# Cross-attention and a mixture of experts: values and denominators in one product, turned by 32x32 blocks on VectorE

### What does this kernel compute?

```python
def xattn(query, kv_source, w_q, w_k, w_v, w_o):       # 16 heads of 8
    q = (query @ w_q.T).reshape(B, T_q, N_HEADS, HEAD_DIM)
    k = (kv_source @ w_k.T).reshape(B, T_kv, N_HEADS, HEAD_DIM)
    v = (kv_source @ w_v.T).reshape(B, T_kv, N_HEADS, HEAD_DIM)
    attn = softmax(einsum('bqhd,bkhd->bhqk', q, k) * HEAD_DIM ** -0.5)
    out = einsum('bhqk,bkhd->bqhd', attn, v).reshape(B, T_q, D_MODEL)
    return out @ w_o.T

def ffn(x, Wr, Wg, Wu, Wd, Sg, Su, Sd, expert_bias):   # 8 experts of 64, 2 used; shared one of 128
    logits = xf @ Wr + expert_bias
    top_v, top_i = top_k(logits, 2)
    rw = zeros_like(logits).at[arange(T)[:, None], top_i].set(softmax(top_v))
    gate, up = einsum('td,edf->tef', xf, Wg), einsum('td,edf->tef', xf, Wu)
    eo = einsum('tef,efd->ted', silu(gate) * up, Wd)
    return einsum('te,ted->td', rw, eo) + silu(xf @ Sg) * (xf @ Su) @ Sd

x = x + tanh(g_xattn[0]) * xattn(layernorm(x), ctx_1024, w_q, w_k, w_v, w_o)
x = x + tanh(g_ffn[0]) * ffn(layernorm(x), Wr, Wg, Wu, Wd, Sg, Su, Sd, expert_bias)
```

### Which lines change?

A product of a pair of heads has its 16 rows of values and 2 rows of denominators together, since two columns of ones stand beside the values in `vx`; the products with blocks of ones are gone. The result lies by feature, with the queries in the columns. VectorE turns it by 32x32 blocks (`values_turned`), so that queries lie on partitions, takes the reciprocal of 16 columns, multiplies, and turns the result back into `oT`. `down` of tile s - 5 stands ahead of the transposes in step s, where `down` of tile s - 4 ended the step. The lists of all engines are in a new order; the core of the steps is shown, the first and last steps are cut.

```diff
-        vx = sbuf("vx", [P, 2, SEQS * QUADS, 2, 48])
...
         pT = sbuf("pT", [P, PAIRS, P])
-        rden = sbuf("rden", [P, P])
+        pv = sbuf("pv", [P, PAIRS, 32])
+        rden = sbuf("rden", [P, PAIRS, 2])
+        attn = sbuf("attn", [P, PAIRS, 2, HD])
         oT = sbuf("oT", [P, P])
...
         Q, K, V = (ps_qkv[:, P * i:P * (i + 1)] for i in range(3))
-        O, Y2, Y1, D = (ps_o[:, P * i:P * (i + 1)] for i in range(4))
+
+
+        PV = ps_o[:, 0:2 * P].rearrange("p (b k c i) -> p b c k i", b=SEQS, k=2, c=2)
+        Y2, Y1 = ps_o[:, 2 * P:3 * P], ps_o[:, 3 * P:4 * P]
...
-        def v_window(slot, b, pair):
-            c = pair % 2
-            return vx[:, slot, QUADS * b + pair // 2, :, :].rearrange("p c w -> p (c w)")[:, 32 * c:32 * c + 32]
...
             for s in range(4, 13):
+                second_norm(s - 3)
+                copy_values(s)
                 copy_second_norm(s - 3)
                 copy_keys(s + 1)
+                copy_queries(s + 1)
+                tanh(s - 3, 0)
                 exponentials(s, 0)
-                tanh(s - 3, 0)
                 exponentials(s, 1)
-                copy_queries(s + 1)
+                top_ratio(s - 3)
+                copy_probs(s, 0)
                 copy_products(s - 4, 0)
+                copy_probs(s, 1)
                 copy_products(s - 4, 1)
-                copy_probs(s, 0)
-                copy_probs(s, 1)
-                top_ratio(s - 3)
                 tanh(s - 3, 1)
-                second_norm(s - 2)
-                copy_values(s + 1)
...
             for s in range(4, 13):
                 top_picks(s - 4)
                 router_weights(s - 4)
+                masked_keys(pool, s + 1)
                 weigh(pool, s - 4, 0)
                 weigh(pool, s - 4, 1)
                 second_inverse_root(s - 2)
-                masked_keys(pool, s + 1)
                 top_share(s - 3)
...
             dve.memset(vx[:], 0.0).then_inc(vx_zeroed, 1)
+            dve.wait_ge(vx_zeroed, 1)
+            for h2 in range(2):
+                ones = dve.memset(vx[SEQ * h2:SEQ * (h2 + 1), :, :, :, 2 * HD + h2:2 * HD + h2 + 1], 1.0)
+            ones.then_inc(vx_set, 1)
...
+            def values_turned(t):
+                dve.wait_ge(pv_ready, t + 1)
+                dve.transpose(pv[:].rearrange("p j r -> p (j r)"), ps_o[:, 0:2 * P]).then_inc(pv_turned, 1)
+
             def inverse_denominators(t):
-                dve.wait_ge(pv_ready, t + 1)
-                dve.reciprocal(rden[:], D).then_inc(rden_done, 1)
+                dve.wait_ge(pv_turned, t + 1)
+                dve.reciprocal(rden[:], pv[:, :, 2 * HD:2 * HD + 2]).then_inc(rden_done, 1)
+
+            def divided_values(t):
+                dve.wait_ge(rden_done, t + 1)
+                dve.tensor_tensor(attn[:], pv[:, :, 0:2 * HD].rearrange("p j (h d) -> p j h d", d=HD),
+                                  rden[:].rearrange("p j (h o) -> p j h o", o=1).broadcast_to([P, PAIRS, 2, HD]),
+                                  ALU.mult).then_inc(attn_done, 1)
 
             def attention_output(t):
-                dve.wait_ge(rden_done, t + 1)
-                dve.tensor_tensor(oT[:], O, rden[:], ALU.mult).then_inc(oT_ready, 1)
+                if t >= 1:
+                    dve.wait_ge(y1_ready, t)
+                dve.wait_ge(attn_done, t + 1)
+                dve.transpose(oT[:], attn[:].rearrange("p j h d -> p (j h d)")).then_inc(oT_ready, 1)
 
...
             for s in range(4, 13):
-                if s >= 5:
-                    second_residual(s - 5)
+                gated(s - 4, 1)
                 maximum(s)
                 second_norm_rest(s - 3)
+                gated_up(s - 4, 1)
+                values_turned(s - 1)
                 shift(s, 0)
                 shift(s, 1)
                 inverse_denominators(s - 1)
+                router_logits(s - 3)
+                divided_values(s - 1)
+                router_max(s - 3)
+                gated(s - 3, 0)
                 attention_output(s - 1)
-                router_logits(s - 3)
-                gated(s - 3, 0)
-                router_max(s - 3)
+                second_mean(s - 2)
+                if s >= 5:
+                    second_residual(s - 5)
+                router_index(s - 3)
                 gated_up(s - 3, 0)
                 first_residual(s - 1)
-                router_index(s - 3)
                 second_stats(s - 1)
-                gated(s - 3, 1)
-                second_mean(s - 1)
-                gated_up(s - 3, 1)
...
                 pe.wait_ge(pT_copied[1], t + 1)
-                for c in range(2):
-                    for quad in range(QUADS):
-                        pe.matmul(D[32 * quad:32 * quad + 32, :], cb[:, B_ONES + 32 * c:B_ONES + 32 * (c + 1)],
-                                  pT[:, 2 * quad + c, :], start=(c == 0), stop=(c == 1), tile_position=(0, 32 * quad))
                 for b in range(SEQS):
                     cols = slice(SEQ * b, SEQ * (b + 1))
                     for c in range(2):
                         for quad in range(QUADS):
-                            pair = 2 * quad + c
-                            mm = pe.matmul(O[32 * quad:32 * quad + 32, cols], v_window(t % 2, b, pair), pT[:, pair, cols],
-                                           start=(c == 0), stop=(c == 1), tile_position=(0, 32 * quad))
+                            mm = pe.matmul(PV[32 * quad:32 * quad + 32, b, c, :, :], vx[:, t % 2, QUADS * b + quad, c, :],
+                                           pT[:, 2 * quad + c, cols].rearrange("p (k i) -> p k i", k=2),
+                                           start=True, stop=True, tile_position=(0, 32 * quad))
                 mm.then_inc(pv_ready, 1)
                 issued["values"] += 1
...
             def down(t):
-                pe.wait_ge(oT_ready, issued["values"])
+                pe.wait_ge(pv_turned, issued["values"])
                 pe.wait_ge(x1_done, issued["output"])
                 pe.wait_ge(out_ready, t)
...
             for s in range(4, 13):
                 scores(s)
                 second_norm_transposed(s - 3)
+                weighted_values(s - 1)
                 projections(s + 1)
-                weighted_values(s - 1)
                 gate(s - 3, 0)
                 up(s - 3, 0)
+                if s >= 5:
+                    down(s - 5)
+                probs_transposed(s, 0)
                 products_transposed(s - 4, 0)
+                probs_transposed(s, 1)
                 products_transposed(s - 4, 1)
-                probs_transposed(s, 0)
-                probs_transposed(s, 1)
                 output_projection(s - 1)
                 gate(s - 3, 1)
                 up(s - 3, 1)
-                down(s - 4)
...
```

More of the change, by code:

```diff
@@ L346, in _ @@
-            tanh(0, 0); exponentials(3, 0); exponentials(3, 1); copy_keys(4); copy_queries(4); copy_probs(3, 0)
-            tanh(0, 1); second_norm(1); copy_probs(3, 1); top_ratio(0); copy_values(4)
+            copy_values(1); exponentials(0, 0); round_weights(0); exponentials(0, 1); copy_probs(0, 0); copy_keys(2)
+            copy_probs(0, 1); copy_queries(2); exponentials(1, 0); exponentials(1, 1); copy_values(2)
+            copy_probs(1, 0); copy_probs(1, 1); copy_keys(3); round_weights(1); copy_queries(3); exponentials(2, 0)
@@ L348, in _ @@
+            exponentials(2, 1); copy_probs(2, 0); second_norm(0); copy_probs(2, 1); copy_second_norm(0)
+            copy_values(3); copy_keys(4); tanh(0, 0); exponentials(3, 0); exponentials(3, 1); copy_probs(3, 0)
+            copy_queries(4); copy_probs(3, 1); top_ratio(0); tanh(0, 1)
             for s in range(4, 13):
+                second_norm(s - 3)
+                copy_values(s)
                 copy_second_norm(s - 3)
                 copy_keys(s + 1)
+                copy_queries(s + 1)
+                tanh(s - 3, 0)
@@ L363, in _ @@
[L363 to L372, removed]
@@ L373, in _ @@
-            top_ratio(15); tanh(15, 0); copy_products(14, 0); tanh(15, 1); copy_products(14, 1)
-            copy_products(15, 0); copy_products(15, 1)
+            second_norm(10); copy_values(13); copy_second_norm(10); copy_keys(14); copy_queries(14); copy_values(14)
+            exponentials(13, 0); tanh(10, 0); exponentials(13, 1); top_ratio(10); copy_probs(13, 0); second_norm(11)
+            copy_probs(13, 1); copy_products(9, 0); tanh(10, 1); copy_keys(15); copy_products(9, 1)
+            copy_second_norm(11); tanh(11, 0); copy_queries(15); second_norm(12); exponentials(14, 0)
@@ new lines, in _ @@
+            exponentials(14, 1); copy_products(10, 0); top_ratio(11); tanh(11, 1); copy_products(10, 1)
+            copy_probs(14, 0); copy_probs(14, 1); copy_second_norm(12); tanh(12, 0); tanh(12, 1); second_norm(13)
+            top_ratio(12); exponentials(15, 0); exponentials(15, 1); copy_probs(15, 0); copy_second_norm(13)
+            copy_values(15); copy_probs(15, 1); tanh(13, 0); copy_products(11, 0); copy_products(11, 1)
```

(60 more changed lines are left out.)

53 lines of the change are left out of this document (25 added, 28 removed).

### What did one profiled run look like?

The page is one execution under the profiler, slowest core; times in us unless marked ns, Lnnn a source line. Parts: engine busy times, 40 slices in busy tenths (PEclk is TensorE's granted clock), DMA queues, the critical chain, the costliest instruction groups (busy, mean ns, idle before and its releaser), DMA issues.

```text
span 143.4 us, 4869 instructions
## 1 busy us (share of the span) xinstructions
PE 130.9 (91%) x1778; PEld 112.7 (79%) x1778; DVE 116.5 (81%) x331; ACT 94.8 (66%) x278; POOL 92.3 (64%) x214
## 2 busy tenths in 40 slices
PE   7968887999999999999999999999997998887963
PEld 7946664869897989898988989797986788776952
DVE  4296999999898979798989898988989597675660
ACT  2555976969677776869594949497945955644420
POOL 1061956579786959585858585858659786778220
PEclk9999999999999999999999999999999999999999
DMA  4991010001010102020101010100001000000010
GB/s 117 312 397 51 0 41 2 27 17 37 22 40 17 42 0 59 0 59 5 55 5 55 5 55 0 51 11 23 0 0 27 0 18 5 18 5 18 0 37 18
DMA packets 5638, 5.92 MB, mean 41 GB/s; under 512 B 624, under 2 KB 4848, under 8 KB 5616
## 3 DMA queue, kind: packets, MB, share of 16 engines
q1 hardware_dynamic: 5040, 4.70, 10.5%
q10 hardware_dynamic: 576, 0.92, 2.0%
HBM read 4.57 MB, written 1.05 MB: 39 GB/s over the span
## 4 chain that ended last, share of the span: by engine, by line
PE 56%; ACT 14%; DVE 12%; POOL 7%; issue 5%; DMA 4%; POOLq 0%; ACTq 0%; DVEq 0%
PE ps_o L745 9%; PE ps_s L663 5%; PE ps_o L676 4%; PE ps_s L652 4%; DMA ctx<-ctx_x 4%; ACT probs L307 4%; PE ps_s L734 4%; PE ps_g L705 4%; PE ps_u L705 3%; PE ps_o L683 3%; DVE row_max L471 3%; ACT pT L313 3%; PE ps_u L622 3%; DVE probs L478 2%; PE ps_g L706 2%
## 5 line engine op out<-in xcount | busy, mean ns | idle before, releaser
L307 ACT ACTIVATE probs<-probs,rstd 128x512 f32<-128x512 f32 x32 | 22.7, 718 | 9.1 <-DVE probs L478 9.0
L219 POOL TENSOR_TENSOR hw<-hu,rw 128x256 f32<-128x256 f32 (+1 forms) x31 | 22.2, 733 | 5.8 <-DVE rw L560 4.3
L471 DVE TENSOR_REDUCE row_max<-ps_s 128x16 f32<-128x1024 f32 x16 | 19.5, 1221 | 2.8 <-PE ps_s L652 1.9
L745 PE MATMUL ps_o<-we,hT 128*128 128x128 f32 x160 | 20.6, 276 | 0.3 <-ACT hT L338 0.3
L478 DVE TENSOR_TENSOR probs<-ps_s,row_max 128x512 f32<-128x512 f32 x32 | 20.8, 682 | 0.1
L526 DVE SCALAR_TENSOR_TENSOR sg<-th,ps_g 128x384 f32<-128x384 f32 (+1 forms) x32 | 15.4, 482 | 6.1 <-ACT th L328 6.0
L745 PEld LDWEIGHTS ps_o<-we,hT 128*128 128x128 f32 x160 | 19.2, 191 | 0.7 <-issue 0.6
L328 ACT ACTIVATE th<-ps_g 128x384 f32<-128x384 f32 (+1 forms) x32 | 14.2, 443 | 7.2 <-PE ps_g L707 7.0
L230 POOL TENSOR_TENSOR km<-kT,ca 128x512 f32<-128x512 f32 x15 | 15.6, 1042 | 4.6 <-ACT kT L284 4.6
L533 DVE TENSOR_TENSOR hu<-sg,ps_u 128x384 f32<-128x384 f32 (+1 forms) x32 | 15.5, 484 | 1.0
L485 DVE RECIPROCAL rden<-ps_o 128x128 f32<-128x128 f32 x16 | 15.1, 945 | 0.7 <-PE ps_o L683 0.7
(11 more groups left out here) (91 smaller groups left out, 317.5 us busy)
## 6 DMA issues: line engine op xcount, KB each, us to landing
ctx<-ctx_x SPq DMA_DIRECT2D x14, 128.0 KB, 2.4
out<-x_all SPq DMA_DIRECT2D x16, 64.0 KB, 1.5
we<-w_ffn SPq DMA_DIRECT2D x1, 576.0 KB, 8.4
we<-w_ffn SPq DMA_DIRECT2D x1, 388.0 KB, 7.4
x_all<-x SPq DMA_DIRECT2D x1, 384.0 KB, 5.9
x_all<-x ACTq DMA_DIRECT2D x1, 384.0 KB, 7.8
ca<-consts_a SPq DMA_DIRECT2D x1, 258.0 KB, 3.4
ctx<-ctx_x ACTq DMA_DIRECT2D x2, 128.0 KB, 4.8
```

The lines of the kernel that those rows point to most:

```text
L219: eng.tensor_tensor(hw[:, part[f]].rearrange("p (e f) -> p e f", f=FE), hu[:, part[f]].rearrange("p (e f) -> p e f", f=FE), rw[:, e0:e1].r ...
L307: act.activation(half, half, ACT.Exp, scale=rstd1[:, t:t + 1]).then_inc(probs_ready[c], 1)
L471: dve.tensor_reduce(row_max[:].rearrange("p (q h) -> p q h", h=4), ps_s[:, :, 0:4 * SEQ].rearrange("p q (h k) -> p q h k", k=SEQ), AX.X, A ...
L745: mm = pe.matmul(Y2, hT[:, c, :], we[:, E_D + P * c:E_D + P * (c + 1)], start=(c == 0), stop=(c == CHUNKS - 1))
```

### What were the times without the change?

| what | value |
|---|---|
| time, median of 3 runs | 145.24 us (145.22 to 146.18) |
| profiled execution | 145.17 us, span 143.4 us |
| busy, share of the span | PE 130.9 us (91%), DVE 116.5 (81%), ACT 94.8 (66%), POOL 92.3 (64%) |
| granted clock | 1.00 |
| PE busy, 38 to 98 us | 60.00 us of 60.00 |
| maximum (L471) of two steps in a row | starts at 83.30 and at 90.84 us |
| DVE idle before L526 at 89.48 us | 0.55 us, waits for ACT L328 |
| oT product (L489) on DVE, 128 columns from PSUM | 289 ns |

### What was predicted before the run?

TensorE was taken to bound the kernel, with VectorE close behind. 0.4 us over nine equal steps gives 3.5 us, start and end some 0.5 us: 145.2 - 4.0 = 141.2 us, range 138.5 to 145.0.

### Faster or slower?

The edit saved 2.8% of the run time.

| | before | changed |
|---|---|---|
| time, median | 145.31 us (145.22 to 146.18) | 141.26 us (140.88 to 142.57) |
| ratio | | 0.9721, 95% interval 0.968 to 0.9762 |
| profiled execution | 145.17 us, span 143.4 us | 142.57 us, span 140.8 us |
| granted clock, mean | 1.00 | 0.976 |
| maximum of tile 1 starts | 13.51 us | 15.71 us |

The time lies 0.06 us beside the forecast, but the three parts of the span don't: up to the maximum of tile 4 the start is 2.8 us longer, the eight steps from tile 4 to tile 12 are 3.1 us shorter, and what follows is 2.3 us shorter. These parts are those of the profiled execution, the longest of the four: its span is 2.6 us shorter than before, where the median time is 4.05 us shorter. The three others have spans of 139.1 to 139.8 us and mean clocks of 0.986 to 0.988.

What follows compares the result with a forecast made beforehand.

Steps and rivals of the forecast that it cites:

- TensorE bounds the kernel: From 38 to 98 us TensorE is busy all the time; without the denominators' products its 7.54 us step falls to 7.0 to 7.1.
- The order costs some of this: Second gating product and first turn delay the exponentials 0.8 us, output projection waits behind down's residual; both just fit about 7.15 us.
- Size of a step's gain: In the nine equal steps: 0.4 us each, 3.5 us in all, with a step of about 7.15 us.
- the tighter chain: On VectorE: its step falls from 7.0 of 7.54 to about 6.75 us, more tightly chained.
- VectorE gets lighter by 0.3 us: Per step, VectorE's two turns, small reciprocal and product take about 0.9 us, for 1.2 us taken away.
- Start and end, together 0.5 us shorter: Outside the equal steps, where TensorE is 10.8 of 15 us busy at last, only some 0.5 us more is gained.
- The way to the other side: Turns cost twice the estimate; VectorE and the chain from maximum to copies set a 7.7 us step, time 147 us; slower 0.10.

### Why was the prediction right in its time, and where it was wrong?

The changed kernel took 141.26 us; 141.2 us had been forecast, in a range of 138.5 to 145.0 us. That it came within 0.06 us is luck: the sum came out by parts that cancel, and its first step was wrong. (It is also loose by 0.1 us, as nine steps of 0.4 us are 3.6 and not 3.5 us.)

**Main cause of the measured outcome.** The equal steps fell from 7.54 to 7.17 us because two things were done together: the products of ones left TensorE, and the new order moved operations in the ring in which ScalarE and VectorE waited for each other, and took down out of the stretch between the second up and the scores. Neither gives this alone. With the products alone taken out of the kernel before (and the same work left on VectorE, so that the output is wrong), the step stayed at 7.54 us and the time fell by only 0.5% (ratio 0.9947). With the products put back into the changed kernel, its order and its turns kept, the step was 7.55 us and the time 147.4 us. Both together gave 7.17 us, 3.1 us over the eight steps from tile 4 to tile 12. The last third of the kernel is 2.3 us shorter besides, and the start took 2.8 us back in the profiled execution.

**"TensorE bounds the kernel": wrong for the kernel before.** The step of the prediction was: TensorE is busy all the time, so 0.46 us less of it makes the step 0.4 us shorter; VectorE's idle time was read as 0.55 us in a step and next to nothing elsewhere, which left no room for a ring. The busy share was 15.00 of 15 us, but it was still 14.86 of 15 us with the products out and the step unchanged. What showed the bound, with the products out as in the kernel before, were waits that looked small: VectorE 0.55 us before the second gating, for ScalarE's tanh, and ScalarE 0.93 us before the exponentials, for VectorE's shift. Between these waits each of the two engines had a row without gaps, and the two rows, one behind the other, were exactly one step (85.00 to 92.54 us, 7.54 us). Moving the copy of the queries, the top ratio and the second mean out of these rows, with down moved as well and the products out, brought the step to 7.31 us and the time to 142.78 us, against 7.53 us and 144.36 us with down moved alone. The kernel before shows the same two waits, 0.55 and 0.93 us. So a ring of waits allowed no step under 7.54 us in the old order, with the products or without. TensorE was about as long: with the products in and the new order the step was 7.55 us. That the two were equal in the old order is an inference, as no run shortened the ring there with the products left in. The prediction saw only TensorE. In the changed kernel the products' time does count: put back, they cost 0.38 us a step.

**"The order costs some of this": wrong in its sign.** The new order was read as a cost, because a gating product and a turn stand between maximum and shifts. That reading of the chain held: from the maximum to the exponentials are 2.77 us (83.36 to 86.13) where they were 2.11 us (83.30 to 85.41), 0.66 us later where 0.8 us was forecast. But what the order freed elsewhere was worth more. With the new products and turns in the old order the kernel took 153.21 us, 12 us more than in the new one. That is the largest effect of all runs. A division that took 1.17 instead of 0.34 us in every second step, beside GpSimd's masking of the keys, is one part. Down's place is a large one: with it alone put back to the end of the step the changed kernel took 149.8 us and its step 8.2 us.

**Size of a step's gain: nearly right.** 0.4 us were forecast from the distance between the starts of the two groups (0.46 us) less the tighter chain; 0.37 us were measured. The distance of the starts was nearer to the products' price than their busy time of 0.64 us: put back, they cost 0.38 us a step, while VectorE's division got 0.3 us shorter in the same steps. But this price is only paid where the ring is out of the way; in the kernel before it was nothing a step.

**VectorE gets lighter by 0.3 us: wrong, its terms were too small.** The turn over 256 columns took 440 ns (400 estimated), the turn over 128 columns 304 ns (200), the reciprocal over 16 columns 236 ns (200) and the division 470 ns in the mean (250). Together 1.45 us, against 1.05 us estimated and 1.23 us taken away. From one start to the next they take about 1.3 us of a step, where 0.9 us were estimated and the two old ones took 1.19 us. VectorE's busy time per step went only from 6.73 to 6.63 us, and its 6.73 us before had been put at 7.0. The division's price depends on what GpSimd does at that moment: 0.27 to 0.29 us near the two ends of the kernel, 0.59 to 0.66 us in the equal steps of the changed kernel, and up to 1.17 us in the old order's steps.

**Start and end, together 0.5 us shorter: wrong, two larger amounts that cancel.** The maximum of tile 4 came 2.76 us later than before in the profiled execution, in which the clock fell twice; its mean of 0.976 against 0.986 to 0.988 in the others lets one expect less there. The cause is one line, which the prediction didn't mention: the warming products of TensorE stand behind the third projections, which wait 2.7 us for the context, instead of ahead of them. After that wait the granted clock was 0.50 from 12 to 14 us, and the warming products ran in it, ahead of the scores. With this line alone put back the maximum of tile 4 came at 30.31 us, and the kernel took 139.24 us (ratio 0.9539), 2.0 us less than the changed kernel. Without this line the time would have lain 2 us under the forecast, still within its range. The end, from the maximum of tile 12 on, was 2.29 us shorter, 52.56 to 50.27 us: 1.2 us up to the maximum of tile 15 and 1.1 us behind it. With the products put back into the changed kernel this stretch took 51.8 us, with them taken out of the kernel before 52.2 us, so that each of the two changes alone made it shorter by less (0.8 and 0.4 us).

**The way to the other side: half there.** It said that the turns could cost twice their estimate and the chain over them then set a step of 7.7 us. The turn over 256 columns did not cost twice (440 for 400 ns), the division nearly did (470 for 250 ns), and in the old order the kernel with the turns was slower than the one before, at 153.21 us. In the new order the chain had room: the exponentials came 0.66 us later and the last copies still ended 0.50 us ahead of the next scores (89.25 and 89.75 us).

### What carries over to other kernels?

An engine that shows 100% busy beside others at 90% is not yet the only bound: look for the two or three short waits that come back in every step, and follow the rows between them once round. If they add up to the step, that ring is a bound as well, and work taken off the full engine gives little until the ring is shortened too (here 0.5%). Where two limits are about equal, change both, and test each alone: here each alone left the step at 7.5 us. Keep an eye on where TensorE's warming products stand: here they belonged ahead of the wait that they were to bridge, and behind it they cost at least 2.0 us.

### What did the runs show of the hardware?

The division reads two operands from SBUF, and the product that it replaced read PSUM. In two steps of the old order it took 0.34 and 1.17 us, and both times it ended 0.15 us behind GpSimd's masking of the keys, which was running or had just begun. In the equal steps of the changed kernel it took 0.59 to 0.66 us, starting 0.3 to 0.4 us behind GpSimd's weighing, and 0.27 to 0.29 us at the end of the kernel. The Trainium skill, page "SBUF — State Buffer", section "SBUF: two separate sides", states that a VectorE operation with two SBUF inputs and a GpSimd operation that reads SBUF take the port pair they share as an exclusive lock, for a whole instruction. By that rule the 1.17 us are a wait for the lock, and the trace agrees in both cases. The counterpart is the changed kernel with the products of ones put back: its lists on VectorE and GpSimd are the same, but in the equal steps the division starts 0.05 to 0.12 us before the weighing, and takes 0.29 us (0.31 us in the first). So it is the moment of the start that decides; whether the wait is for the port pair itself, the traces don't show.

A reciprocal took 945 ns for 128 columns from PSUM and 236 ns for 16 columns from SBUF; columns and source changed together, so their shares stay open. Turning 128 columns of float32 by 32x32 blocks took 304 ns and turning 256 columns from PSUM 440 ns, about what a plain operation over the same columns would (285 ns for 128).

The granted clock fell to its lower level in the start after TensorE had been idle for 2.7 us, and matrix products that had taken 0.39 us took 0.64 us; with four warming products in front of the same wait, which left 1.36 us of it, it stayed at 1.00 there.
